# Decoder block with routed experts: rows weighted at eviction and summed by adding scatters into two buffers

### What is the reference?

```python
probs = jax.nn.softmax(x2 @ gate_w.T, axis=-1)
top_w, top_i = jax.lax.top_k(probs, TOPK)                 # TOPK = 4
top_w = top_w / jnp.sum(top_w, axis=-1, keepdims=True)
wfull = jnp.sum(jax.nn.one_hot(top_i, E) * top_w[..., None], axis=1)
gu = jnp.einsum('th,eih->tei', x2, w1)
g, u = (gu[..., :I], gu[..., I:])
down = jnp.einsum('tei,ehi->teh', silu(g) * u, w2)
routed = jnp.einsum('te,teh->th', wfull, down)
return hid + (routed + shared).reshape(b, s, h)
```

### What was edited?

The four weights of a token are no longer applied at the end. The 16 weights of each token (zero for experts not chosen) are appended to its row of `x2d`, so a gathered row has 272 elements instead of 256. For each slot VectorE picks each row's weight of the slot's expert (`dve_slot_weight`), and ScalarE multiplies by it while it evicts. The scatter adds to `ya[0]` (even slots) or `ya[1]` (odd slots), each with one row per token and 128 rows for padding; both are filled with zeros early in the kernel. As an add is a read and a write of the row, each scatter waits for the landing of the scatter two before it. At the end `ya[1]` is loaded in one piece when the odd scatters are done, `ya[0]` in four parts when all are, and VectorE adds both to `x` in eight additions; TensorE, the diagonal matrices and ScalarE's evictions at the end are gone. Rows of a partition are now eight successive tokens. On VectorE the weights are made before the token list, and the first `expert_low` comes ahead of it.

```diff
+XW = D + E3
-        xg = sb("xg", [P, 4, D])
+        xg = sb("xg", [P, 4, XW])
-        yb = nc.dram_tensor("yb", [TOPK * N + SLOTS * P, D], F32, kind="Internal").ap()
+        ya = [nc.dram_tensor(f"ya{i}", [N + P, D], F32, kind="Internal").ap() for i in range(2)]
@@ def sp_shared(sp):
+            sp.wait_ge(s_init, 3)
+            for a in ya:
+                sp.dma_start(a.rearrange("(t p) d -> p t d", p=P),
+                             zb[:, :].bitcast(F32).unsqueeze(1).to_broadcast([P, NT + 1, D])).then_inc(s_bo, 16)
@@ def sp_moe(sp):
+            sp.wait_ge(s_rt, RT_W)
+            sp.dma_start(x2d.rearrange("(p t) d -> p t d", t=NT)[:, :, D:XW], chosen[:, :, :]).then_inc(s_xd, 16)
             sp.wait_ge(s_dn, 2 * SC)
             sp_expert(sp, 3, GROUPS[3])
-            for b in range(4):
+            for b in (1, 3):
                 sp.wait_ge(s_sc[b], 16 * ((SLOTS - 1 - b) // 4 + 1))
-            view = yb[0:TOPK * N, :].rearrange("(g t p k) d -> g p t (k d)", g=4, p=P, k=TOPK)
+            sp.dma_start(YA[0], ya[1][0:N, :].rearrange("(p t) d -> p t d", t=NT)).then_inc(s_bo, 16)
+            for b in (0, 2):
+                sp.wait_ge(s_sc[b], 16 * ((SLOTS - 1 - b) // 4 + 1))
+            sp.wait_ge(n4.tr, TURNED + SLOTS)
+            sp.wait_ge(s_wc, SLOTS)
             for g in range(4):
-                sp.dma_start(YK[g], view[g]).then_inc(s_yk[g], 16)
+                sp.dma_start(YA[1][:, 2 * g:2 * g + 2, :],
+                             ya[0][0:N, :].rearrange("(p t) d -> p t d", t=NT)[:, 2 * g:2 * g + 2, :]).then_inc(s_yk[g], 16)
@@ def pool_scatter(pool, s):
             pool.wait_ge(s_oe3, 2 * H3 + s + 1)
-            pool.indirect_dma_start(yb[:, :], bass.IndirectOffsetOnAxis(ap=dst[:, s:s + 1], axis=0), ysb[:, s % 4, :], None)\
+            if s >= 2:
+                pool.wait_ge(s_sc[(s - 2) % 4], 16 * ((s - 2) // 4 + 1))
+            else:
+                pool.wait_ge(s_bo, 48)
+            pool.indirect_dma_start(ya[s % 2][:, :], bass.IndirectOffsetOnAxis(ap=dst[:, s:s + 1], axis=0), ysb[:, s % 4, :],
+                                    None, compute_op=ALU.add)\
                 .then_inc(s_sc[s % 4], 16)
@@ def pool_moe(pool):
-            pool.wait_ge(s_xd, DONE + 32)
+            pool.wait_ge(s_xd, DONE + 48)
@@ def act_slot_out(act, s):
-            act.activation(ysb[:, s % 4, :], YS_PS[s % 2][:, 0:D], ACT.Copy).then_inc(s_oe3, 1)
+            act.wait_ge(s_wc, s + 1)
+            act.activation(ysb[:, s % 4, :], YS_PS[s % 2][:, 0:D], ACT.Copy, scale=wc[:, s % 4:s % 4 + 1]).then_inc(s_oe3, 1)
@@ def pe_moe(pe):
-            pe_zeros(pe, TAIL_WARM, SUM_PS[1])
-            pe.wait_ge(s_gh, E3 + 4 * TOPK)
-            for g in range(4):
-                pe.matmul(SUM_PS[g][:, 0:D], ident[:, :], x[:, 2 * g + 1, :], start=True, stop=False, skip_group_check=True)
-                pe.wait_ge(s_yk[g], DONE + 16)
-                for k in range(TOPK):
-                    mm = pe.matmul(SUM_PS[g][:, 0:D], diag[:, g, k, :], YK[g][:, 1, k * D:(k + 1) * D], start=False,
-                                   stop=(k == TOPK - 1), skip_group_check=True)
+        def dve_slot_weight(dve, s):
+            dve.wait_ge(s_ga[s % RING], 16 * (s // RING + 1))
+            if s >= 2:
+                dve.wait_ge(s_wc, s - 1)
+            if s >= 4:
+                dve.wait_ge(s_oe3, 2 * H3 + s - 3)
+            dve.scalar_tensor_tensor(wmatch[:, s % 2, :], cst[:, C_ROW:C_ROW + E3], esum[:, s:s + 1], RG[s % RING][:, D:XW],
+                                     ALU.is_equal, ALU.mult, accum_out=wc[:, s % 4:s % 4 + 1]).then_inc(s_wc, 1)
@@ def dve_moe(dve):
             dve_rows(dve, 3)
+            dve_weights(dve)
             dve_shared(dve, 3)
             dve_residual(dve, 3)
             dve_shared_out(dve, 0)
+            expert_low(dve, 0, s_gld)
+            dve_tokens(dve)
             dve_slot_experts(dve)
-            dve_tokens(dve)
-            dve_weights(dve)
-            expert_low(dve, 0, s_gld)
...
                     dve_slot_act(dve, s)
+                    dve_slot_weight(dve, s)
...
-            for g in range(4):
-                dve.wait_ge(s_yk[g], DONE + 16)
-                t = 2 * g
-                for k in range(TOPK):
-                    if k:
-                        dve.wait_ge(s_yx, ADDED + TOPK * g + k)
-                    dve.scalar_tensor_tensor(x[:, t, :], YK[g][:, 0, k * D:(k + 1) * D], wkk[:, t, k:k + 1], x[:, t, :],
-                                             ALU.mult, ALU.add).then_inc(s_yx, 1)
+            for i in range(2):
+                for g in range(4):
+                    if i:
+                        dve.wait_ge(s_yk[g], DONE + 16)
+                        dve.wait_ge(s_yx, ADDED + g + 1)
+                    elif g == 0:
+                        dve.wait_ge(s_bo, 64)
+                    xs, ys = (a[:, 2 * g:2 * g + 2, :].rearrange("p t d -> p (t d)") for a in (x, YA[i]))
+                    dve.tensor_tensor(xs, xs, ys, ALU.add).then_inc(s_yx, 1)
```

More of the change, by code:

```diff
@@ L54 @@
 RING = 8
-TAIL_WARM = 36
+XW = D + E3
 HEAD_WARM = (7, 6)
@@ L61 @@
 RT_POS = RT_MASK + 11 + NT
-RT_ESL = RT_POS + 3 * TOPK + 4
-RT_TOK = RT_ESL + 3
+RT_W = RT_POS + 3 * TOPK + 4
+RT_TOK = RT_W + 2
+RT_ESL = RT_TOK + 4
 def decoder_kernel(nc, x_in, tok_in, ctxT_in, wqT_in, wkT_in, wvT_in, woT_in, vec_in, bo_in, ffn_qk_in, ffn_v_in, ffn_o_in,
@@ L1356, in decoder_kernel @@
         pb = sb("pb", [P, NT, TOPK])
-        wkk = sb("wkk", [P, NT, TOPK])
+        wc = sb("wc", [P, 4])
+        wmatch = sb("wmatch", [P, 2, E3])
         dst = sb("dst", [P, SLOTS], I32)
         tok = sb("tok", [P, SLOTS], I32)
-        used = 4 * D * 4 + 4 * KC * P * 4 + 6 * NT * E3 * 4 + 2 * NT * 8 * 4 + 2 * NT * 4 + NT * E3 * 2 + 3 * E3 * 4 + 6 * NT * TOPK * 4 \
+        used = 4 * XW * 4 + 4 * KC * P * 4 + 6 * NT * E3 * 4 + 2 * NT * 8 * 4 + 2 * NT * 4 + NT * E3 * 2 + 3 * E3 * 4 + 5 * NT * TOPK * 4 + 16 + 2 * E3 * 4 \
             + 2 * 192
@@ L1366, in decoder_kernel @@
         prod = sb("prod", [P, 512])
-        diag = sb("diag", [P, 4, TOPK, P])
-        ecmp = sb("ecmp", [1, SLOTS, E3])
-        esum = sb("esum", [1, SLOTS])
+        ecmp = sb("ecmp", [P, SLOTS, E3])
+        esum = sb("esum", [P, SLOTS])
         esl = sb("esl", [1, SLOTS], I32)
@@ L1380, in decoder_kernel @@
         Vk = [accf[:, k * NT * SLOTS:(k + 1) * NT * SLOTS].rearrange("p (t s) -> p t s", t=NT) for k in range(TOPK)]
[L1381 to L1386, removed]
-        yb = nc.dram_tensor("yb", [TOPK * N + SLOTS * P, D], F32, kind="Internal").ap()
+        YA = [hT[:, :, :].rearrange("p q (r d) -> p (q r) d", d=D), h[:, :, :]]
+        hflat = h[:, :, :].rearrange("p t d -> p (t d)")
+        RG = [xg[:, i, :] for i in range(4)] + [hflat[:, i * XW:(i + 1) * XW] for i in range(RING - 4)]
+        x2d = nc.dram_tensor("x2d", [N, XW], F32, kind="Internal").ap()
+        ya = [nc.dram_tensor(f"ya{i}", [N + P, D], F32, kind="Internal").ap() for i in range(2)]
         s_gate = sem("s_gate")
@@ L1405, in decoder_kernel @@
         s_yx = sem("s_yx")
-        DONE, TURNED, SHARES, ADDED, STORED = 16, 4, 2 * SC, 8, 32
+        DONE, TURNED, SHARES, ADDED, STORED = 16, 4, 2 * SC, 8, 48
         s_ga = [sem(f"s_ga{i}") for i in range(RING)]
@@ L1409, in decoder_kernel @@
         s_ta = sem("s_ta")
+        s_wc = sem("s_wc")
         s_yk = s_x
@@ L1413, in decoder_kernel @@
         LG_PS, PF_PS, LS_PS = (bank[1], bank[3]), bank[4], bank[5]
-        SUM_PS = bank[0:4]
         XT_PS, GS_PS, AT_PS, YS_PS = bank[0:2], bank[2:4], bank[4:6], bank[6:8]
         def sp_shared(sp):
+            sp.wait_ge(s_init, 3)
+            for a in ya:
+                sp.dma_start(a.rearrange("(t p) d -> p t d", p=P),
+                             zb[:, :].bitcast(F32).unsqueeze(1).to_broadcast([P, NT + 1, D])).then_inc(s_bo, 16)
             sp.wait_ge(s_x1, B)
@@ L1439, in sp_moe @@
                 sp.wait_ge(n4.h, GT * (g + 1))
-                sp.dma_start(x2d[g * 512:(g + 1) * 512, :].rearrange("(t p) d -> p t d", p=P),
+                sp.dma_start(x2d.rearrange("(p t) d -> p t d", t=NT)[:, GT * g:GT * (g + 1), 0:D],
                              h[:, GT * g:GT * (g + 1), :]).then_inc(s_xd, 16)
@@ L1443, in sp_moe @@
             sp_expert(sp, 2, GROUPS[2])
+            sp.wait_ge(s_rt, RT_W)
+            sp.dma_start(x2d.rearrange("(p t) d -> p t d", t=NT)[:, :, D:XW], chosen[:, :, :]).then_inc(s_xd, 16)
             sp.wait_ge(s_dn, 2 * SC)
             sp_expert(sp, 3, GROUPS[3])
-            for b in range(4):
+            for b in (1, 3):
                 sp.wait_ge(s_sc[b], 16 * ((SLOTS - 1 - b) // 4 + 1))
-            view = yb[0:TOPK * N, :].rearrange("(g t p k) d -> g p t (k d)", g=4, p=P, k=TOPK)
+            sp.dma_start(YA[0], ya[1][0:N, :].rearrange("(p t) d -> p t d", t=NT)).then_inc(s_bo, 16)
[3 more added lines that the diff above has]
+            sp.wait_ge(s_wc, SLOTS)
             for g in range(4):
```

(61 more changed lines are left out.)

### What did one profiled run look like?

One profiled execution on the slowest core, in us unless ns is written; L12 is line 12 of the kernel. 1 busy time (PEld: TensorE's weight loads), 2 busy tenths in 40 slices (PEclk: granted clock), 3 DMA queues, 4 the chain that ended last, 5 costly groups with the idle time before them and its releaser, 6 DMA issues.

```text
span 674.6 us, 13445 instructions
## 1 busy us (share of the span) xinstructions
PE 616.4 (91%) x4135; PEld 539.5 (80%) x4145; DVE 420.2 (62%) x1087; ACT 350.3 (52%) x1120; POOL 313.9 (47%) x397
## 2 busy tenths in 40 slices
PE   8789888999889999999999999998997898889897
PEld 5667667888779999999999999986896787678775
DVE  5686887887656666666666666675895563333324
ACT  2577878443466566565646565664621434333330
POOL 8798886005433333333333334252016676666340
PEclk9799999999999999999999999998998988998899
DMA  5998920300001001010101010224805322223118
GB/s 186 205 159 194 158 25 1 114 34 2 1 0 42 24 6 57 0 62 0 62 0 62 0 62 0 81 87 95 220 22 159 113 86 86 87 86 88 62 65 310
DMA packets 27985, 52.36 MB, mean 78 GB/s; under 512 B 4235, under 2 KB 16011, under 8 KB 27851
## 3 DMA queue, kind: packets, MB, share of 16 engines
q1 hardware_dynamic: 22371, 38.79, 22.1%
q0 software_dynamic: 4512, 12.33, 5.8%
q10 hardware_dynamic: 1056, 0.66, 0.7%
HBM read 39.31 MB, written 12.45 MB: 77 GB/s over the span
## 4 chain that ended last, share of the span: by engine, by line
PE 63%; DVE 12%; another core or an unknown queue 6%; ACT 6%; issue 5%; POOL 4%; DMA 3%; SPq 1%; ACTq 0%; DVEq 0%; POOLq 0%
PE bank L228 40%; PE bank L1661 5%; PE bank L1139 2%; PE bank L1651 2%; PE bank L507 2%; DMA hx<-yb 2%; POOL p L628 2%; PE bank L1224 1%; PE bank L1130 1%; PE bank L1632 1%; DVE ctxTl L1251 1%; PE bank L523 1%; PE bank L1589 1%; PE bank L1621 1%
## 5 line engine op out<-in xcount | busy, mean ns | idle before, releaser
L281 POOL TENSOR_TENSOR p_sb<-p_sb,prec 128x256 f32<-128x256 f32 (+1 forms) x128 | 62.2, 506 | 141.5 <-DVE prec L275 141.5
L268 ACT ACTIVATE p_sb<-bank,nmax 128x256 f32<-128x256 f32 x64 | 30.4, 474 | 89.9 <-DVE nmax L261 89.9
L1876 DVE COPY hx<-bank 88x256 f32<-88x256 f32 x47 | 19.7, 420 | 75.2 <-PE bank L1651 38.1
L618 ACT ACTIVATE p<-bank,nmax 128x256 f32<-128x256 f32 (+1 forms) x128 | 52.5, 424 | 20.1 <-DVE nmax L610 19.5
L1476 POOL DMA_INDIRECT yb<-hx,dst x47 | 47.3, 1007 | 27.0 <-ACT hx L1529 16.9
L628 POOL TENSOR_TENSOR p<-p,rec 128x512 f32<-128x512 f32 x48 | 50.1, 1053 | 16.5 <-DVE rec L623 16.2
L228 PE MATMUL bank<-hTh,w3h 128*128 128x512 f32 x128 | 53.0, 414 | 1.8 <-DVE hTl L222 1.8
L228 PE MATMUL bank<-G,xTh 128*128 x188 | 53.2, 367 | 0.0
L1661 PE MATMUL bank<-wd,hx 88*128 x188 | 52.6, 406 | 0.0
L228 PE MATMUL bank<-hTh,w3l 128*128 128x512 f32 x128 | 50.4, 394 | 0.0
L228 PE MATMUL bank<-hTl,w3h 128*128 128x512 f32 x128 | 50.0, 391 | 0.0
(11 more groups left out here) (263 smaller groups left out, 2111.2 us busy)
## 6 DMA issues: line engine op xcount, KB each, us to landing
Gf<-in SPq DMA_DIRECT2D x16, 352.0 KB, 6.2
qk<-staged SPq DMA_DIRECT2D x36, 128.0 KB, 6.9
staged<-qk SPq DMA_DIRECT2D x8, 512.0 KB, 9.1
w<-in SPq DMA_DIRECT2D x16, 256.0 KB, 3.3
wd<-in SPq DMA_DIRECT2D x1, 2816.0 KB
wv<-in SPq DMA_DIRECT2D x9, 256.0 KB, 3.5
wo<-in SPq DMA_DIRECT2D x9, 256.0 KB, 2.6
hx<-yb SPq DMA_DIRECT2D x2, 1024.0 KB, 10.2
```

The costliest lines, as they stand in the source:

```text
L268: act.activation(p_sb[:, k, 0:256], S_PS[k][:, 0:256], ACT.Exp, bias=nmax[:, k, 0:1], accum_out=sums[0]).then_inc(u.ex, 1)
L281: pool.tensor_tensor(p, p, r.to_broadcast(p.shape), ALU.mult).then_inc(u.pn, 1)
L618: act.activation(job.probs(n % 2)[:, k, :], job.scores()[:, k, :], ACT.Exp, bias=nmax1[:, n % 2, i:i + 1], accum_out=sums1[:, n % 2, i:i + ...
L1876: dve.tensor_copy(aT[:, s % 2, :, :], AT_PS[s % 2][0:DC, 0:2 * P].rearrange("p (c k) -> p c k", c=2))\
```

### How long did it take before?

| what | value |
|---|---|
| median of 3 runs | 675.49 us (670.99 to 678.01) |
| profiled execution: time, span | 676.53 us, 674.6 us |
| mean granted clock | 0.975 |
| PE busy | 616.4 us (91%) |
| DVE busy | 420.2 us (62%) |
| ACT busy | 350.3 us (52%) |
| POOL busy | 313.9 us (47%) |
| DMA, whole span | 52.36 MB, mean 78 GB/s |
| software queue (gathers and scatters) | 12.33 MB, 5.8% of 16 engines' span |

### What did the forecast say?

TensorE was taken to bound the routed stage at 2.81 us a slot. Last landing 658.7, first megabyte 661.8, additions to 667.0 and a 2.7 us store gave an end near 669.7; likeliest 670.5 us, range 664 to 684.

### Did it help?

New time over old: 1.0356, so slower.

The changed kernel takes 698.78 us (median of 10 runs, 698.05 to 703.08) against 675.24 us before (10 runs): ratio 1.0356, 95% interval 1.0326 to 1.0386, 23.5 us slower. The profiled execution took 706.33 us, span 704.5 us at a mean granted clock of 0.959.

The account below looks back on a forecast made before the run.

Parts of the forecast that it names:

- The routed stage is bound by TensorE: Routed stage: TensorE sets the scatters' pace, 129 us for 46 intervals, 2.81 us each; the change removes no matrix work.
- should fit into idle time: Routed slots: the one added 16-wide VectorE operation in each of 47 slots was to fit into idle time.
- The rival: Routed stage: adding scatters take 6 us, two chains 138 us instead of 129, end near 682 us; slower by over 1% 0.28.
- the sum: Scatter landing 3.5 us plus 1 us wait, first megabyte at 661.8, additions to 667.0, store 2.7 us: end near 669.7.
- More GpSimd time per scatter would act in the same way: Routed stage: longer GpSimd scatters would also slow the kernel, with slack of 0.24 us a slot; slower by over 1% 0.28.
- The tail: After the last scatter: fewer loads and eight VectorE additions of about 0.65 us bring the end 5 us earlier.
- The head: Before the scatters: weights' store and zero fills fall where DMA queues have room; gathers start within 1 us of before.

### Why was the prediction wrong?

The kernel became 23.5 us slower (698.8 for 675.2 us); forecast were 670.5 us, 5 us faster, in a range of 664 to 684.

**Main cause.** The adding scatters land later, and the change makes the kernel wait for landings in two places. With nothing changed but the adds made plain writes, the kernel took 674.9 us (ratio to before 0.9996): 23.9 us hang on the add. An add is seen three ways in the traces: 144 packets for a scatter instead of 48 and 1.2 instead of 0.3 us on each of 16 DMA engines, 1.59 instead of 0.99 us of GpSimd, and a landing 3.8 instead of 2.4 us after the start. GpSimd's longer occupation is not the costly part: a memset of 0.65 us behind every plain scatter kept it without a gap at 3.08 us a slot, and the kernel took 674.1 us (an adding scatter with its gather needs 3.19). That leaves the landing; it was not lengthened by itself in any run, but the traces show what it does.

The first place is a loop over two slots, which bounds the first 34 scatters. From an adding scatter's start to the eviction that waits for its buffer are 3.9 us, from there over silu, product, weight and gather to the next scatter but one 3.2 us: 7.1 us for two slots, 3.57 each. With plain writes the same turn took 2.5 and 3.2 us. The first 34 scatters took 121.8 us, 110.6 with plain writes and 99.9 before. Picking the weights two slots earlier, which opens this loop, brought them to 107.5 us and the kernel from 698.8 to 689.2 us, with the adds in place. The second place is the wait of each scatter for the one two before it. It bounds the last ten scatters, at 4.5 us a pair: the last 13 took 29.9 us, where plain writes let the kernel catch up in 21.4.

**"The routed stage is bound by TensorE", and the new VectorE operation "should fit into idle time".** The first failed step. The operation itself is short (0.23 and 0.08 us), but it is what now frees a gather buffer, two slots later than TensorE's transposes did. As gathers and scatters share GpSimd's queue in order, this wait reaches the scatters. With short landings it costs less: the same late release built into the kernel before, without adds, took 682.3 us (ratio 1.0086, 5.9 us), where the adding kernel gained 9.5 us when the release was made early. In the kernel with plain writes the early release was no gain (679.8 against 674.9 us); those runs had more TensorE standstills and a lower granted clock, so the comparison is open. The prediction looked at the cost of the operation and not at what waits for it.

**The rival, two chains of adding scatters "138 us instead of 129", at a landing of 6 us.** The right suspect, with half of the mechanism. The landing was 3.8 us, near the 3.5 that the sum used. Up to the 34th scatter two slots take 7.1 us, so the wait for the scatter two before held nothing; the ring of eviction buffers did, well below 6 us. In the last ten the chain did bind, at 4.5 us for two, and cost there 5.9 us against plain writes (22.6 for 16.7 us). That is about TensorE's own pace of 2.26 us a slot, so against the kernel before it shows mainly as a lag that is never made up. The page "DMA: Bandwidth & Descriptors" of the Trainium skill, in "Rules for kernel authors", says that an accumulating DMA reads its destination and writes it later, with nothing holding the bytes in between. That is why the change has this chain of waits; no run here leaves the wait out. What the trace shows is the longer transfer, 3.8 us against 2.4.

**"More GpSimd time per scatter would act in the same way, as its slack is 0.24 us a slot."** Wrong in size, and in the mean that it starts from. The 2.81 us a slot before are 3.03 for the 34 scatters with a gather in front and 2.25 for the rest, so against 2.57 the slack was 0.46 us where it counts. The add took 0.6 us more, over that slack too, and yet 0.65 us alone cost nothing: the first 34 scatters took 105.3 us with it for 99.9 before, and the last 13 made that up with 23.7 for 29.2. With the early release and adds GpSimd did become the bound, at 3.19 us a slot while it gathers. Part of the slack is TensorE's standstills: between 512 and 660 us the chain of the kernel before has 34 us in 9 pieces that wait for an unknown queue, up to 5.8 us long.

**The tail.** Right in mechanism and nearly in size: from the last scatter's start to the end 15.6 us for 20.4, 4.8 us less, where the prediction's 5 us already contained 1 us of waiting. Eight additions took 5.0 us where 5.2 were estimated.

**The head.** The first gather came 0.8 us later, measured from the first late expert load, as forecast (within 1 us). The first scatter came another 2.6 us later, which was not in the sum; it did so with plain writes too (25.8 us from first gather to first scatter, 23.0 before).

The sum thus had the gain of the tail right and took the pace of 47 slots, 129 us of the time, for granted. That the later release of a gather buffer, GpSimd's order and the ring of eviction buffers now closed a loop over two slots was not in it.

### What carries over to other kernels?

Before a cost per iteration is called hidden, follow each semaphore that moved: who is released by the new operation, and in which queue does the released one stand in front of something else. Then count how many iterations such a loop covers; its length over that number is the bound. A ring of four buffers did not cover an adding scatter that lands after 3.8 us once the loop spanned only two slots; with 2.4 us the same late release cost 5.9 us in the kernel before.

Split a mean pace where the work of an engine changes. Here 2.81 us a slot were 3.03 while GpSimd gathered and 2.25 afterwards. An engine that falls behind in the first stretch (GpSimd with 0.65 us more a slot) loses nothing in the end if the second leaves it room; a wait for a landing in the second takes this room away.

### What was not expected of the hardware?

An indirect scatter of 128 rows of 1 KB with an add took 144 packets for 48 and 18.8 us of DMA time for 5.3, GpSimd 1.59 us for 0.99, and landed after 3.8 us for 2.4.

A copy of VectorE from SBUF to SBUF (128x512, float32) took 9.99 us instead of 0.42 to 1.18 in the profiled executions of the changed kernel and of its variant with early weights, while GpSimd ran 21 memsets one behind the other. The timeline of the changed kernel:

```profile
14.56 4.00 POOL L1999 MEMSET vb<- 128x544 f32 x8
...
14.70 9.99 DVE L555 CAST qk<-qk 128x512 fp32r<-128x512 f32 x1
...
18.50 5.66 POOL L597 MEMSET qk<- 128x512 f32 x12
24.10 0.31 POOL L2001 MEMSET gate<- 128x256 f32 x1
```

The copy ends 0.3 us behind the last of them. "SBUF — State Buffer" of the Trainium skill, in "SBUF: two separate sides", says that VectorE and GpSimd share a pair of ports by an exclusive lock, held for a whole instruction while the other fully blocks. The trace agrees in part: the memsets ran faster in this stretch (4.00 us for eight, 5.03 with plain writes) and the copy stood. But it stood through all 21 instructions, and why it did so here, while it took only 1.2 us in the runs with plain writes, no run shows. With the memsets held back until VectorE's splits were done the copy took 0.42 us, and the kernel 696.8 instead of 698.8 us, a difference within the noise.
